# The lower bound of a denominator: one maximum on GpSimd, or two activations on ScalarE

### What does this kernel compute?

```python
num = nf + nb - ekv + euk * vf
den = df + db - ek + euk
base = jax.nn.sigmoid(r) * (num / jnp.maximum(den, 1e-08))
...
gate, up = x @ lut[gate_idx].T, x @ lut[up_idx].T
h = silu(gate) * up
out = h @ lut[down_idx].T
```

### Which lines change?

The maximum of the denominator and 1e-8 on GpSimd is taken out. In its place ScalarE computes relu(den - 1e-8) in place, takes the logarithm of that plus 1e-8, and adds 1e-8 to the tile in place for the refinement, between the logarithm and the exponential. The two constants lie in a tile of two columns, filled once at the start by GpSimd; the waits for the constants count two more.

```diff
+        least = sb("least", [P, 2])
...
             def reciprocal_of(u):
-                act.wait_ge(S["den_ready"], u + 1)
+
+                least = v["least"]
+                act.wait_ge(S["den_part"], u + 1)
                 if u >= 2:
                     act.wait_ge(S["newton"], u - 1)
                     act.wait_ge(S["ratio_done"], u - 1)
-                nc.scalar.activation(rec[u % 2], den[u % 2], ACT.Ln).then_inc(S["ln_done"], 1)
+                nc.scalar.activation(den[u % 2], den[u % 2], ACT.Relu, bias=least[:, 0:1]).then_inc(S["den_ready"], 1)
+                act.wait_ge(S["den_ready"], u + 1)
+                nc.scalar.activation(rec[u % 2], den[u % 2], ACT.Ln, bias=least[:, 1:2]).then_inc(S["ln_done"], 1)
                 act.wait_ge(S["ln_done"], u + 1)
+                nc.scalar.activation(den[u % 2], den[u % 2], ACT.Identity, bias=least[:, 1:2]).then_inc(S["den_full"], 1)
                 nc.scalar.activation(rec[u % 2], rec[u % 2], ACT.Exp, scale=-1.0).then_inc(S["recip_done"], 1)
...
-            def guard(u):
-                pool.wait_ge(S["den_part"], u + 1)
-                G.tensor_scalar(den[u % 2], den[u % 2], DEN_MIN, None, ALU.max).then_inc(S["den_ready"], 1)
-
             def refine(u):
+                pool.wait_ge(S["den_full"], u + 1)
                 pool.wait_ge(S["recip_done"], u + 1)
                 G.tensor_tensor(den[u % 2], den[u % 2], rec[u % 2], ALU.mult).then_inc(S["newton"], 1)
...
                 end_steps(3 * u)
-                if u >= 1:
-                    guard(u - 1)
                 if 1 <= u < U:
                     low(u)
                 if u >= 1:
...
+    nc.gpsimd.memset(v["least"][:, 0:1], -DEN_MIN).then_inc(pool_consts, 1)
+    nc.gpsimd.memset(v["least"][:, 1:2], DEN_MIN).then_inc(pool_consts, 1)
+    pool.wait_ge(pool_consts, 4)
```

More of the change, by code:

```diff
@@ L106, in build @@
         names = """k_low fwd_scans back_started back_scans one_added weighed x_lo0 x_lo1 x_lo2 x_lo3 x1_out2 x1_out3 k_ahead k_in0 k_in1 x_in0 x_in1 x_in2 x_in3 xb_in0 xb_in1 x1_out0 x1_out1 x1_back cur_ready k_capped ek_ready ekv_ready
-            e_ready e_capped t0_ready den_scans den_part num_scans num_half den_sum num_sum den_ready lifted num_full ln_done
+            e_ready e_capped t0_ready den_scans den_part num_scans num_half den_sum num_sum den_ready den_full lifted num_full ln_done
             recip_done newton quotient ratio_done base0_ready logits_done l0_chain top_done exps_done picked picked_hi
@@ L351, in _ @@
                     nc.scalar.activation(ebh[:, :], eb[:, :], ACT.Copy).then_inc(v["eb_hi"], 1)
-                    act.wait_ge(v["pool_consts"], 3)
+                    act.wait_ge(v["pool_consts"], 5)
                     nc.scalar.activation(v["ones_r"][:, :], v["ones"][0:E, :], ACT.Copy).then_inc(v["eb_hi"], 1)
@@ L1515, in constants_pool @@
     nc.gpsimd.memset(ident[:, :], 0.0).then_inc(pool_consts, 1)
-    pool.wait_ge(pool_consts, 2)
+    nc.gpsimd.memset(v["least"][:, 0:1], -DEN_MIN).then_inc(pool_consts, 1)
+    nc.gpsimd.memset(v["least"][:, 1:2], DEN_MIN).then_inc(pool_consts, 1)
+    pool.wait_ge(pool_consts, 4)
     nc.gpsimd.affine_select(out=ident[:, :], in_=ident[:, :], compare_op=ALU.not_equal, fill=1.0, base=0,
@@ L1522, in constants_pe @@
     pe.wait_ge(v["consts_in"], 48)
-    pe.wait_ge(v["pool_consts"], 3)
+    pe.wait_ge(v["pool_consts"], 5)
     nc.tensor.matmul(v["ps_a"][:, 0:B], v["ones"][:, :], v["cond_t"][:, :], start=True,
```

### What does the profiler show before the change?

The page is one execution under the profiler, slowest core; times in us unless marked ns, Lnnn a source line. Parts: engine busy times, 40 slices in busy tenths (PEclk is TensorE's granted clock), DMA queues, the critical chain, the costliest instruction groups (busy, mean ns, idle before and its releaser), DMA issues.

```text
span 670.2 us, 6171 instructions
## 1 busy us (share of the span) xinstructions
PE 569.2 (85%) x2030; PEld 381.1 (57%) x2030; DVE 539.0 (80%) x626; ACT 393.6 (59%) x466; POOL 259.0 (39%) x189
## 2 busy tenths in 40 slices
PE   3888987880578888798789999887999899999998
PEld 1335332530354545464468888665788666688886
DVE  4999999979999999999878789888998978511113
ACT  5236325677998899969566785374678547111111
POOL 3785765470000000002157686566798553100000
PEclk9899988995679798999979999996999899999999
DMA  8000000011000000000132010115211011500001
GB/s 271 22 0 1 16 31 16 1 47 35 17 12 12 13 12 12 12 1 16 49 109 79 16 56 24 64 48 158 78 36 43 17 47 48 170 19 0 1 1 63
DMA packets 16383, 28.03 MB, mean 42 GB/s; under 512 B 2464, under 2 KB 4000, under 8 KB 16352
## 3 DMA queue, kind: packets, MB, share of 16 engines
q1 hardware_dynamic: 16352, 27.65, 12.5%
HBM read 19.25 MB, written 8.39 MB: 41 GB/s over the span
## 4 chain that ended last, share of the span: by engine, by line
PE 26%; DVE 22%; issue 14%; POOL 8%; ACT 7%; DMA 0%; DVEq 0%; POOLq 0%; ACTq 0%
PE ps_u L1143 9%; PE ps_d L1184 8%; DVE ring L1377 8%; PE ps_g L1143 8%; ACT ring L698 3%; DVE ring L1409 2%; POOL packed L1077 2%; DVE wl L1382 2%; POOL km_rounds L1065 2%; ACT L901 1%; POOL packed L1081 1%; DVE s_rounds L1270 1%; DVE s_rounds L1261 1%; DVE ps_u L1252 1%; DVE packed L679 1%
## 5 line engine op out<-in xcount | busy, mean ns | idle before, releaser
L698 ACT ACTIVATE ring<-packed,lut_in,lut_d 128x1536 f32<-128x1536 uint8 (+1 forms) x104 | 144.2, 1460 | 14.7 <-DVE ring L1377 14.7
L1143 PE MATMUL ps_g<-xh,wh 128*128 128x512 f32 x144 | 63.7, 442 | 52.1 <-DVE wl L1382 43.5
L1057 POOL TENSOR_SCALAR ek_rounds<-kb_rounds 128x512 f32<-128x512 f32 x16 | 26.5, 1655 | 160.7 <-DMA kb_rounds<-in_k 159.5
L1377 DVE COPY_PREDICATED ring<-packed,ring 128x3072 f32<-128x3072 uint8 (+1 forms) x26 | 81.0, 3121 | 0.8 <-PEq L220 0.8
L1252 DVE TENSOR_TENSOR ps_u<-act_h,ps_u 128x512 f32<-128x512 f32 x35 | 24.2, 690 | 68.8 <-PE ps_u L1143 66.8
L940 ACT ACTIVATE hh<-ps_u 128x512 fp32r<-128x512 f32 x35 | 20.9, 597 | 90.7 <-DVE ps_u L1252 90.7
L1143 PEld LDWEIGHTS ps_g<-xh,wh 128*128 128x128 f32 x144 | 29.7, 206 | 68.5 <-DVE wl L1382 50.2
L901 ACT ACT_TABLE_LOAD x52 | 66.7, 1283 | 0.9
L1143 PE MATMUL ps_u<-xh,wh 128*128 128x512 f32 x144 | 59.4, 413 | 2.9 <-DVE hl L1257 2.9
L1143 PE MATMUL ps_g<-xh,wl 128*128 128x512 f32 x144 | 61.5, 427 | 0.0
L1143 PE MATMUL ps_g<-xl,wh 128*128 128x512 f32 x144 | 61.5, 427 | 0.0
(11 more groups left out here) (235 smaller groups left out, 1393.9 us busy)
## 6 DMA issues: line engine op xcount, KB each, us to landing
kb_rounds<-in_k SPq DMA_DIRECT2D x16, 256.0 KB, 2.6
packed<-in_idx SPq DMA_DIRECT2D x11, 192.0 KB, 2.3
kb_first<-in_k SPq DMA_DIRECT2D x8, 256.0 KB, 5.1
xb_first<-in_x SPq DMA_DIRECT2D x8, 256.0 KB, 5.3
base_rounds<-in_x SPq DMA_DIRECT2D x8, 256.0 KB, 3.1
xs_rounds<-x_scratch SPq DMA_DIRECT2D x8, 256.0 KB, 2.8
y<-xs_rounds SPq DMA_DIRECT2D x8, 256.0 KB, 2.1
xs_rounds<-in_x SPq DMA_DIRECT2D x8, 256.0 KB, 2.7
```

The lines of the kernel that those rows point to most:

```text
L698: return nc.scalar.activation(dst, bit0, ACT.Identity, bias=v["lut_in"][:, 2 * n:2 * n + 1], scale=v["lut_d"][:, n:n + 1])
L1057: G.tensor_scalar(ek[u % 2], kb[u % 2], KMAX, None, ALU.min).then_inc(S["k_capped"], 1)
L1143: ins = nc.tensor.matmul(out, w[at][:, a], m[:, c, :], start=c == 0 and n == 0, stop=c == CC - 1 and n == 2)
L1377: V.copy_predicated(even, mask[:, None, :].to_broadcast([P, 2, mask.shape[1]]), odd).then_inc(pairs_done, 1)
```

### How long did it take before?

| what | value |
|---|---|
| time, median of 3 runs | 672.03 us |
| profiled execution | 671.98 us, span 670.2 us |
| busy share of the span: PE, DVE, ACT, POOL | 85%, 80%, 59%, 39% |
| 340 to 580 us: PE busy | 39.92, 40.00, 30.96, 39.33, 37.51, 37.10 us of 40 us each |
| the same stretches: POOL busy | 25.98, 30.73, 23.56, 30.39, 27.48, 16.74 us |
| the same stretches: ACT busy | 25.68, 28.28, 20.81, 26.08, 28.41, 19.51 us |
| chain that ended last | PE 26%, DVE 22%, issue 14%, POOL 8%, ACT 7% |
| in that chain, POOL's lines 1077, 1065, 1081 | 2%, 2%, 1% |

### Did it help?

The kernel now needs 1.4% more time.

The changed kernel takes 681.19 us (median of 4 runs, 679.85 to 684.16) against 671.38 us for the kernel before, measured beside it. The ratio is 1.0144 with a 95% interval of 1.0114 to 1.0174: slower by 1.4%, or 9.8 us. The profiled execution took 684.16 us, the longest of the four, against 671.98 us before, so the differences read from the two traces belong to 12.2 us and not to 9.8.

What follows compares the result with a forecast made beforehand. TensorE was taken to set the pace in the later rounds. Some 5 us lost by VectorE, less perhaps 2 us back, left 3 us, partly absorbed by TensorE's slack: about 1.5 us slower, 673.5 us, range 666 to 681 us.

Steps and rivals of the forecast that it cites:

- The direction: Whole kernel: about 1.5 us slower net; chance of slower by over 0.5% 0.34, within 0.5% 0.41.
- GpSimd's maximum, hidden beside ScalarE's table load and eviction: Later rounds: of the maximum's 26.9 us ScalarE waited only 9.7 us, 0.6 us per unit; the rest ran hidden.
- The rival: Later rounds: GpSimd's in-order queue holds them, freeing 26.9 us gives 667 us; faster by over 0.5% had chance 0.25.
- Two activations at 0.63 us, 1.26 us per unit: ScalarE, sixteen later units: two added 128x512 operations priced like the Ln and Exp beside them, 20.2 us in all.
- The reciprocal 0.65 us later per unit: ScalarE's chain in the later rounds: 1.26 us added less 0.6 us of wait saved, 10.5 us later in all.
- Half of the delay absorbed by units with slack, some of the rest by TensorE: Later rounds: half the delay meets units without slack, VectorE loses some 5 us; TensorE's slack absorbs some of the remaining 3.
- 2 us back for VectorE's lift, its product with k, with GpSimd quiet: VectorE's lift into SBUF: 934 ns beside GpSimd against 699 ns into PSUM; perhaps 2 us returns without the maximum.

### Why was the prediction wrong?

The main cause: two more activations of 128x512 in each of sixteen units (a denominator, its reciprocal and its quotient), with a longer Ln, make ScalarE's list 1.5 us longer per unit, and the other engines wait for what stands behind in that list. The measured steps, in ratios to the kernel before, are -0.34% for the maximum taken out (669.44 us with neither bound), +0.95% for the activations as load on ScalarE (675.29 us with them behind the reciprocal) and +0.83% for their place ahead of it, the longer Ln included (681.19 us): together +1.44%. Each of the last two is uncertain by some 0.4%.

- **The direction** was forecast as slightly slower, 673.5 us, and it is slower; the size was missed, 9.8 us where 1.5 were forecast.
- **GpSimd's maximum, hidden beside ScalarE's table load and eviction: right in the kernel before.** Taking it out by itself gained 0.34%. The rival, that the queue on GpSimd holds the rounds and the time falls to 667 us, has that much truth and no more. What the maximum is worth is no constant, though: with the two activations added behind a maximum that stays, the kernel took 690.27 us (ratio 1.0265), so there the maximum costs 1.21%.
- **Two activations at 0.63 us, 1.26 us per unit: too small.** The price came from rows of activations without a bias from a tile, though the trace before had one with it, an exponential of 722 ns. The trace after has 0.72 us for the Relu, the Ln and the Identity, so the Ln grew too: 0.723 + 0.724 + 0.723 + 0.615 = 2.785 us of activations against 1.264 us, 1.5 us per unit. The Trainium skill, "ScalarE: Activation LUTs", section "What ACT_TABLE_LOAD costs", says that each bias or scale read through a pointer to a [128,1] column adds about 93 ns to an activation; the rows agree, 724 - 631 = 93 ns.
- **The reciprocal 0.65 us later per unit: near.** From the end of the denominator to the end of the Exp the mean grew from 5.83 to 6.66 us, by 0.83 us. The wait ahead of the first activation, 9.7 us for the maximum before, went as forecast, to 0.6 us.
- **Half of the delay absorbed by units with slack, some of the rest by TensorE: the step that failed most.** Of a delay of 10.5 us the sum let some 5 us reach VectorE. VectorE's waits at the two products that end a unit rose from 8.3 to 21.9 us, by 13.6 us, while its waits for TensorE, at the product of the feed-forward's two halves, fell by only 2.5 us over the whole execution, from 66.8 to 64.3 us. The rounds grew by 11.9 us between the first and the last denominator, in a profiled execution that was 12.2 us longer than before. So little of the delay was absorbed.
- **2 us back for VectorE's lift, its product with k, with GpSimd quiet: did not happen.** The lifts into SBUF took 929 ns on average against 934 before. That mean was misread: it is made of six lifts of 0.69 us and two of 1.65 us, before and after alike. Before, four of the six short ones ran beside GpSimd's maximum, so it had cost the lift nothing. The two long ones ran beside GpSimd's product of two tiles, which stays; that this product is what lengthens them is not tested.
- **Left out altogether: ScalarE's load.** The sum asked only when the reciprocal would come. With the two activations behind the Exp, the reciprocal and its refinement came no later after their denominator, and the kernel with the maximum kept still took 679.97 us (ratio 1.0112). VectorE then waited 7.8 us for the Silu, before 1.9. In the change that wait stays at 1.8 us, which fits a VectorE that is already held up at the reciprocal.

The Trainium skill, "Perfetto Trace Analysis", section "Identifying the Most-Contended Engine", names occupancy, for VectorE, ScalarE and GpSimd, as the measure by which to find the engine to work on. From 340 to 600 us before, VectorE was busy 210.62 us of 260, ScalarE 151.94 and GpSimd 154.88: VectorE stands first, and the trace agrees in that the loss shows as VectorE's waits. ScalarE and GpSimd were about equal in it, yet 26.9 us taken from GpSimd gave 0.34%, and 23.2 us put on ScalarE, out of the chain, cost 0.95%. Occupancy did not tell these two apart; but one was work taken away and the other work added, so they are not mirror images.

TensorE's granted clock does not explain the loss. Two of the changed kernel's four runs had 0.945 over the execution and took 680.51 and 679.85 us; runs of the kernel before at 0.944 to 0.949 took 669.76 to 672.54 us. With the two activations behind the Exp and the maximum kept, the profiled span was 6.8 us longer than before, while TensorE was busy 566.8 us, before 569.2: there the loss is wait. Not settled is how the 574.4 us that TensorE was busy in the changed kernel's profiled execution, 5.2 us more than before, came about; its clock was 0.930 there, 0.939 before.

### What carries over to other kernels?

Before work is moved from one engine to another, look at what stands ahead of and behind it in the receiving engine's list: here two activations per unit on a list that others wait on cost about as much behind the critical result (0.95%) as their place ahead of it added on top (0.83%). An operation that waits beside something longer can be almost free where it is: 26.9 us of a maximum were worth 0.34%. Moved in line behind that longer thing it is paid for: 24.4 us of activations more than with neither bound cost 1.78% (0.9966 to 1.0144), some 12 us, so about half of their time. Take an operation's price from rows with the same operands, a bias from a tile included, and look at the single times behind a mean. Waits of kernels of different length are compared over the whole execution: a fixed window cuts the longer one at another point of its work.

### What did the runs show of the hardware that was not expected?

A 128x512 activation with its bias from a tile takes 0.724 us on average, for Relu, Ln and Identity alike; the Ln without one takes 0.631 us. GpSimd's maximum of a 128x512 tile with a constant took 1.48 us at its quickest here, and its product of two such tiles 1.27 us: one operand less did not make it faster. VectorE's product of two tiles into SBUF took 0.69 us beside that maximum and 1.65 us beside a product of two tiles on GpSimd; with its output in PSUM it took 0.70 us beside either.
